# State-space layer with a mixture of experts: one bank for the scan's exponents, exponentials of the cumulated sizes broadcast from memory, chunk outputs in two banks in turn

**Trace summary.** One profiled execution on the slowest core, in us unless ns is written; L12 is line 12 of the kernel. 1 busy time (PEld: TensorE's weight loads), 2 busy tenths in 40 slices (PEclk: granted clock), 3 DMA queues, 4 the chain that ended last, 5 costly groups with the idle time before them and its releaser, 6 DMA issues.

```text
span 619.1 us, 10825 instructions
## 1 busy us (share of the span) xinstructions
PE 521.0 (84%) x3390; PEld 355.8 (57%) x3390; DVE 448.0 (72%) x1311; ACT 385.1 (62%) x609; POOL 347.8 (56%) x799
## 2 busy tenths in 40 slices
PE   0779357979989889989989989986996899999993
PEld 0558114646656656656656656664774577777773
DVE  5681508769879779779779779778775677777655
ACT  0773546765876876876876876884334565565652
POOL 5852004546656656656656656657866355555443
PEclk9996559989999999999999999997997999999998
DMA  9500000000000000000000000000601667666641
GB/s 249 115 2 7 13 6 2 1 20 3 19 20 3 19 19 4 19 20 3 19 20 3 19 20 3 18 19 3 156 18 40 140 154 173 157 146 146 160 109 51
DMA packets 35971, 32.69 MB, mean 53 GB/s; under 512 B 7131, under 2 KB 25356, under 8 KB 35915
## 3 DMA queue, kind: packets, MB, share of 16 engines
q1 hardware_dynamic: 34667, 31.53, 20.4%
q10 hardware_dynamic: 1248, 0.48, 0.3%
HBM read 23.05 MB, written 4.65 MB: 45 GB/s over the span
## 4 chain that ended last, share of the span: by engine, by line
PE 43%; DVE 25%; POOL 11%; ACT 10%; issue 9%; DMA 2%; SPq 1%; POOLq 0%; DVEq 0%; ACTq 0%
DVE xbc L986 10%; PE proj L1309 8%; PE proj L1363 8%; PE sx_bank L1390 5%; PE ys_bank L1291 4%; PE ys_bank L1390 4%; DVE st L887 3%; DVE LE L974 3%; POOL xn_tile L792 2%; ACT LE L570 2%; DVE Xdt L967 2%; ACT L570 2%; PE ys_bank L1282 1%; PE tail_bank L1247 1%; DVE mv L890 1%
## 5 line engine op out<-in xcount | busy, mean ns | idle before, releaser
L986 DVE SCALAR_TENSOR_TENSOR xbc<-proj,cw,xbc 128x1021 f32<-128x1021 f32 (+2 forms) x90 | 115.0, 1278 | 13.3 <-ACT xbc L581 11.9
L1309 PE MATMUL proj<-xT_all,w_in 128*128 128x512 f32 x180 | 93.5, 644 | 15.8 <-DVE xbc L986 15.2
L773 POOL TENSOR_TENSOR Xw<-Xdt,dec_all 128x256 f32<-128x256 f32 x56 | 34.4, 614 | 125.6 <-DVE Xdt L967 125.6
L570 ACT ACTIVATE LE<-exp_bank 128x1024 f32<-128x1024 f32 x64 | 65.6, 1024 | 23.4 <-PE exp_bank L1262 23.2
L644 ACT ACTIVATE exp_bank<-proj,b 128x512 f32<-128x512 f32 x64 | 42.4, 663 | 48.5 <-PE proj L1363 37.3
L766 POOL TENSOR_TENSOR LE<-LE,xbc 128x512 f32<-128x512 f32 x56 | 71.3, 1273 | 0.0
L1363 PE MATMUL proj<-xT_all,w 128*128 128x512 f32 x128 | 64.0, 599 | 1.8 <-ACT exp_bank L644 1.7
L581 ACT ACTIVATE xbc<-proj,cb,cw 128x1024 f32<-128x1024 f32 x30 | 36.2, 1205 | 39.7 <-PE proj L1309 39.7
L1309 PEld LDWEIGHTS proj<-xT_all,w_in 128*128 128x128 f32 x180 | 32.8, 199 | 45.9 <-issue 24.8
L1291 PE MATMUL ys_bank<-LE,Xdt 128*64 128x128 f32 x512 | 52.6, 290 | 0.3 <-DVE gbuf L1000 0.3
L994 DVE TENSOR_TENSOR St<-ys_bank,Sd 128x256 f32<-128x256 f32 x48 | 20.2, 421 | 42.1 <-PE ys_bank L1291 35.9
(11 more groups left out here) (210 smaller groups left out, 1297.5 us busy)
## 6 DMA issues: line engine op xcount, KB each, us to landing
zs<-gates SPq DMA_DIRECT2D x16, 512.0 KB, 5.7
LE<-gates SPq DMA_DIRECT2D x16, 512.0 KB, 6.5
x_all<-in_u SPq DMA_DIRECT2D x16, 256.0 KB, 5.7
x_all<-on SPq DMA_DIRECT2D x16, 256.0 KB, 2.3
out_dram<-LE SPq DMA_DIRECT2D x15, 256.0 KB, 2.4
csl<-cs_rows SPq DMA_DIRECT2D x48, 4.0 KB
w<-in_W SPq DMA_DIRECT2D x2, 256.0 KB
w_in<-in_in_proj_w ACTq DMA_DIRECT2D x1, 386.0 KB, 4.2
```

The lines of the kernel that those rows point to most:

```text
L570: nc.scalar.activation(LE[:, k % TPS, :, :], exp_bank[:, :, :], ACT.Exp).then_inc(S["exp_done"], 1)
L986: nc.vector.scalar_tensor_tensor(y, seq_cols[pair_of(s, JOBS.index(c))][:, 0:SEQ - late], cw[:, c, i:i + 1], y, ALU.mult, ALU.add).then_in ...
L1309: last = mm(seq_pair[pair_of(s, k)][:, m, :], w_in[:, col:col + P], xT_all[:, at:at + MW], start=True, stop=True)
```

**Timings so far.**

| what | value |
|---|---|
| time, median of 3 runs | 620.7 us (618.57 to 620.8) |
| the profiled execution | 621.33 us, its span 619.1 us |
| busy over the span: PE, DVE, ACT, POOL | 84%, 72%, 62%, 56% |
| busy in 218 to 276 us (58 us of projection and scan) | PE 52.29, DVE 46.15, ACT 43.85, POOL 37.26 us |
| busy in 334 to 392 us (58 us of the same) | PE 51.64, DVE 46.40, ACT 41.74, POOL 38.41 us |
| DMA share in these two | 0.05 and 0.03 |
| mean granted TensorE clock | 0.947, and 1.00 in these two stretches |

**Task.**

```python
# layer 1: x + layernorm(scan_block(layernorm(x))); layer 2: x + layernorm(experts(layernorm(x)))
zxbcdt = u @ in_proj_w                      # z, x, B, C, dt
xBC = silu(causal_conv1d(xBC, conv_w, conv_b))          # 4 taps
dt = softplus(dt + dt_bias);  A = -exp(A_log)
X = x * dt[..., None];  A_cum = cumsum(dt * A, -1)      # in each chunk, for each of 4 heads
L = exp(where(l >= s, A_cum[l] - A_cum[s], -inf))
scores = einsum('bcln,bcsn->bcls', C, B)
Y_diag = einsum('bhcls,bcshp->bclhp', scores[:, None] * L, X)
states = einsum('bcln,bhcl,bclhp->bchpn', B, exp(A_cum[..., -1:] - A_cum), X)   # then carried from chunk to chunk
Y_off = einsum('bcln,bchpn,bhcl->bclhp', C, states, exp(A_cum))
y = Y_diag + Y_off + D_param * x
g = y * silu(z);  g = g * rsqrt(mean(g * g) + eps) * norm_w
out = g @ out_proj_w                        # then top-2 of 8 experts and a shared one
```

**Change tried.**

- Bank 0 of `exp_bank` now holds the differences, and bank 1 is one of two banks for the chunks' output and state, in turn with `ys_bank` (`ys_of`); the last sequence uses `ys_bank` alone. TensorE waits for VectorE's reading of the chunk before the last, not of the last one.
- The exponentials of the cumulated sizes are computed once for all chunks (`e_first`, 128x256), written to memory, and broadcast by DMA to 128 partitions of `LE`, half a sequence ahead in each load. The product with `first3` is gone, and ScalarE's exponential of a chunk has 512 columns instead of 1024.
- The mask is part of the product of the differences: rows of `csl` and `csr` that were zero hold a triangle of ones and the mask. The first 15 rows hold other things, so that a small product over 14 columns of each head stays for them.
- GpSimd fills `csl` and `csr` among the casts in place of zeroing them at the start. `STEPS` has another order.

```diff
...
     WEIGH = 8
+    NSIZE = 3 + 3 * H
...
         maskb = sb("maskb", [P, P], bf16)
-        first3 = sb("first3", [P, P], bf16)
         csl = sb("csl", [P, TPS, P], bf16)
...
         tri = le_flat[:, 14 * TN:14 * TN + P]
+        e_first = le_flat[:, 15 * TN:16 * TN]
         mask_f = le_flat[:, 16 * TN:16 * TN + P]
...
         turn_bank = [sx_bank, ys_bank]
+        def ys_of(T):
+
+            return exp_bank[:, 1, :] if T % 2 and T < NT - TPS else ys_bank[:, :]
+
         hbuf = [exp_bank[:, k, :] for k in range(2)]
...
+        e_rows = nc.dram_tensor("e_rows", (1, NT * H * P), f32, kind="Internal").ap()
         cs_rows = nc.dram_tensor("cs_rows", (3, NT * H * P), bf16, kind="Internal").ap()
...
-        names = """started first_consts consts consts_cast zeroed fixed_in rows_out
+        names = """started first_consts consts consts_cast zeroed fixed_in rows_out e_out
             p0_chain p0_newton p0_tr p0_evac p0_dt pre_exp pre_dve pre_pe
...
         S = {n: sem(n) for n in names}
+        e_in = [sem(f"e_in{k}") for k in range(2)]
         cs_in = [sem(f"cs_in{k}") for k in range(2)]
...
             ('chunk', 0), ('conv', 0),
-            ('chunk', 1), ('conv', 1), ('state', 0), ('square', 1), ('exp', 4), ('conv', 2), ('sum', 1),
-            ('chunk', 2), ('outproj', 1), ('ms', 1), ('chain', 1), ('exp', 5), ('job', 1), ('conv', 3), ('exp', 6),
-            ('newton', 1), ('state', 1), ('conv', 4), ('exp', 7), ('apply', 1), ('conv', 5),
-            ('chunk', 3), ('state', 2), ('silu', 0), ('job', 4), ('back', 0), ('state', 3), ('gate', 0), ('job', 2),
-            ('chunk', 4), ('exp', 8), ('x1', 1), ('conv', 6), ('outproj', 0), ('square', 0), ('conv', 7),
-            ('chunk', 5), ('silu', 1), ('sum', 0), ('conv', 8), ('exp', 9), ('state', 4), ('ms', 0), ('chain', 0),
-            ('job', 3),
-            ('chunk', 6), ('conv', 9), ('exp', 10), ('conv', 10), ('logits', 0), ('conv', 11), ('newton', 0),
-            ('state', 5), ('silu', 2),
-            ('chunk', 7), ('apply', 0), ('job', 5), ('x1', 0), ('state', 6), ('silu', 3), ('back', 1), ('exp', 11),
-            ('state', 7), ('logits', 1), ('gate', 1),
+            ('chunk', 1), ('square', 1), ('outproj', 1), ('conv', 1), ('conv', 2), ('state', 0), ('exp', 4),
+            ('sum', 1),
+            ('chunk', 2), ('exp', 5), ('ms', 1), ('chain', 1), ('job', 1), ('conv', 3), ('conv', 4), ('exp', 6),
+            ('newton', 1), ('state', 1), ('exp', 7), ('apply', 1), ('conv', 5), ('exp', 8),
+            ('chunk', 3), ('silu', 0), ('state', 2), ('job', 4), ('state', 3), ('job', 2), ('gate', 0),
+            ('chunk', 4), ('back', 0), ('conv', 6), ('square', 0),
+            ('chunk', 5), ('x1', 1), ('exp', 9), ('conv', 7), ('state', 4), ('silu', 1), ('sum', 0), ('outproj', 0),
+            ('ms', 0), ('conv', 8), ('chain', 0), ('job', 3),
+            ('chunk', 6), ('exp', 10), ('conv', 9), ('conv', 10), ('newton', 0), ('logits', 0), ('conv', 11),
+            ('apply', 0), ('state', 5),
+            ('chunk', 7), ('silu', 3), ('job', 5), ('state', 6), ('back', 1), ('silu', 2), ('exp', 11), ('state', 7),
+            ('gate', 1), ('x1', 0), ('logits', 1),
         ]
...
-            sp.wait_ge(S["consts_cast"], 1)
+            sp.wait_ge(S["consts_cast"], 4)
             for j in range(TPS):
...
                              csp[:, k, :].rearrange("p (a l) -> p a l", a=2)).then_inc(S["rows_out"], 16)
+            sp.wait_ge(S["pre_exp"], 6)
+            sp.dma_start(e_rows[0, :].rearrange("(a r l) -> r a l", a=2, l=P),
+                         e_first.rearrange("p (a l) -> p a l", a=2)).then_inc(S["e_out"], 16)
             sp.wait_ge(S["rows_out"], 48)
+            sp.wait_ge(S["e_out"], 16)
...
+            def load_e(s, half):
+
+                HT = TPS // 2
+                lo = 1 - half
+                at = (s * TPS + half * HT + lo) * (H * P)
+                src = e_rows[:, at:at + (HT - lo) * H * P].rearrange("o (t n) -> o t n", n=H * P)
+                sp.dma_start(LE[:, half * HT + lo:(half + 1) * HT, 0, :], src.to_broadcast([P, HT - lo, H * P])
+                             ).then_inc(e_in[half], 16)
+
             load_rows(0, 0)
             load_rows(0, 1)
+            sp.wait_ge(S["p0_tr"], NM)
+            sp.wait_ge(S["consts_cast"], 7)
+            sp.wait_ge(S["fixed_in"], 16 * (TPS + 1))
+            load_e(0, 0)
+            load_e(0, 1)
...
                         load_rows(s + 1, half)
+                    elif what == "state" and proj and k % (TPS // 2) == TPS // 2 - 1:
+                        half = k // (TPS // 2)
+                        sp.wait_ge(S["c_done"], s * TPS + k + 1)
+                        sp.wait_ge(e_in[half], (s + 1) * 16)
+                        load_e(s + 1, half)
...
                                          ).then_inc(S["pre_exp"], 1)
+                if k == 4:
+                    act.wait_ge(S["pre_dve"], 14)
+                    nc.scalar.activation(e_first, tail_bank[:, 0:TN], ACT.Exp).then_inc(S["pre_exp"], 1)
...
                         wait(act, "c_done", (s - 1) * TPS + k + 1)
-                        nc.scalar.activation(LE[:, k % TPS, :, :], exp_bank[:, :, :], ACT.Exp).then_inc(S["exp_done"], 1)
+                        nc.scalar.activation(LE[:, k % TPS, 1, :], exp_bank[:, 0, :], ACT.Exp).then_inc(S["exp_done"], 1)
                     elif what == "chunk":
...
                     wait(act, "hg_done", g * NPAIR + j - 1)
+                    if g == 0 and j == 1:
+                        act.wait_ge(S["y_done"], NT - TPS)
                     nc.scalar.activation(hbuf[j % 2], src[:, :], ACT.Gelu, bias=b1[:, j:j + 1]
...
             nc.gpsimd.memset(hs[:, :, :], 0.0).then_inc(S["zeroed"], 1)
-            nc.gpsimd.memset(csl[:, :, :], 0.0).then_inc(S["zeroed"], 1)
-            nc.gpsimd.memset(csr[:, :, :], 0.0).then_inc(S["zeroed"], 1)
-            nc.gpsimd.memset(first3[:, :], 0.0).then_inc(S["zeroed"], 1)
-            pool.wait_ge(S["zeroed"], 7)
+            pool.wait_ge(S["zeroed"], 4)
...
                 pool.wait_ge(S["consts"], 16 * len(loads))
+                nc.gpsimd.tensor_copy(maskb[:, :], mask_f).then_inc(S["consts_cast"], 1)
+                nc.gpsimd.tensor_copy(csr[:, :, :].rearrange("p t (h l) -> p (t h) l", h=H),
+                                      mask_f.unsqueeze(1).to_broadcast([P, TPS * H, P])).then_inc(S["consts_cast"], 1)
+                nc.gpsimd.tensor_copy(csl[:, :, :], tri.unsqueeze(1).to_broadcast([P, TPS, P])).then_inc(S["consts_cast"], 1)
                 nc.gpsimd.tensor_copy(fixed[0:3 + 3 * H, :], rows_f[0:3 + 3 * H, :]).then_inc(S["consts_cast"], 1)
-                nc.gpsimd.tensor_copy(first3[0:3, :], rows_f[0:3, H * P:H * P + P]).then_inc(S["consts_cast"], 1)
                 nc.gpsimd.tensor_copy(identb[:, :], ident[:, :]).then_inc(S["consts_cast"], 1)
-                nc.gpsimd.tensor_copy(maskb[:, :], mask_f).then_inc(S["consts_cast"], 1)
                 for c in range(2):
...
-                            pool.wait_ge(S["exp_done"], T + 1)
+                            half = k // (TPS // 2)
+                            if k == 1 or k == TPS // 2:
+                                pool.wait_ge(e_in[half], (s + 1) * 16)
                             pool.wait_ge(S["xbc_ready"], (s + 1) * NCONV)
...
                         if k == 0:
-                            nc.vector.tensor_copy(St[:, 0, :], ys_bank[:, INTER:2 * INTER]).then_inc(S["s_ready"], 1)
+                            nc.vector.tensor_copy(St[:, 0, :], ys_of(T)[:, INTER:2 * INTER]).then_inc(S["s_ready"], 1)
                         elif k < TPS - 1:
                             dve.wait_ge(S["sd_done"], s * (TPS - 2) + k)
-                            nc.vector.tensor_tensor(St[:, k % 2, :], ys_bank[:, INTER:2 * INTER], Sd[:, :], ALU.add
+                            nc.vector.tensor_tensor(St[:, k % 2, :], ys_of(T)[:, INTER:2 * INTER], Sd[:, :], ALU.add
                                                     ).then_inc(S["s_ready"], 1)
...
                                 gbuf[:, c, tile_of(k)], xbc[:, par, c, tile_of(k)], dskip[:, c:c + 1],
-                                ys_bank[:, c * P:(c + 1) * P], ALU.mult, ALU.add)
+                                ys_of(T)[:, c * P:(c + 1) * P], ALU.mult, ALU.add)
                         last.then_inc(S["y_done"], 1)
...
                 if k == 4:
-                    pe.wait_ge(S["consts_cast"], 6)
+                    pe.wait_ge(S["consts_cast"], 7)
                     pe.wait_ge(S["fixed_in"], 16 * (TPS + 1))
...
                         wait(pe, "exp_done", T)
-                        mm(exp_bank[:, 0, :], first3[:, :], csr[:, j, :], start=True, stop=True)
-                        mm(exp_bank[:, 1, :], csl[:, j, :], csr[:, j, :], start=True, stop=False)
-                        mm(exp_bank[:, 1, :].rearrange("p (h l) -> p h l", h=H), identb[:, :],
-                           maskb[:, :].unsqueeze(1).to_broadcast([P, H, P]),
```

(9 more changed lines are left out.)

**Outcome.** Run time stayed within half a per cent, down by 0.42%.

The changed kernel takes 617.7 us (median of 22 runs, 613.43 to 621.17), beside 620.65 us for the kernel before. The ratio is 0.9958, with a 95% interval of 0.9943 to 0.9974. The forecast was 605 us, with a range of 592 to 615. The profiled execution took 617.03 us, its span 615.2 us.

The account below looks back on a forecast made before the run. The prediction took a chain of waits through TensorE and VectorE as the bound, TensorE the tighter. Half of 23 us (products) plus 11 us (bank waits) gave 17 us: 620.7 - 17 + 1 is 605 us, range 592 to 615.

Parts of the forecast that it names:

- TensorE is the tighter of TensorE and VectorE: In the projection-and-scan stretch, TensorE, busy nine tenths of the time, was taken as tighter than VectorE, busy about eight tenths.
- 0.38 us saved for each of some 60 chunks: TensorE's exponent products: one 512-column product and most of another removed per chunk, 23 us over about 60 chunks.
- the small product that stays: TensorE's mask product per chunk, 56 columns instead of 512, estimated at 0.03 to 0.05 us instead of 0.22.
- The half: Share of TensorE's saving and the bank waits counted as reaching the end: of 23 plus 11 us, 17 us.
- The bank waits: TensorE's waits for VectorE's reads of the old output bank: 1.6 us a sequence, up to 11 us in seven, removed.
- ScalarE's shorter exponential: ScalarE's 1.02 us exponential roughly halves, but ScalarE was held to be seldom last; no separate gain was counted.
- The new order of steps as neutral: The changed list of steps was taken to cost and gain nothing.
- The broadcasts might come late, 640 us: Exponentials' 1 MB DMA, estimated 13 us, might lose another 5 us a sequence, adding 35 us; slower had chance 0.08.
- One microsecond more at the start: At the start, the exponentials' trip to memory and back and GpSimd's longer fills were to add about 1 us.

**Why the forecast of 605 us was wrong, and why the change gave 0.42%.**

The main cause: the projection-and-scan round of 46 us is set by chains of dependent steps that pass from engine to engine, and of the eight chunks whose exponents TensorE now makes more cheaply, the chain holds one. TensorE lost 2.72 us of work a round (41.60 to 38.88 us busy), and the round became 0.65 us shorter (46.34 to 45.69). With TensorE's products put back and all else as changed, the round took 46.08 us: 2.90 us of work were worth 0.39 us, one chunk's 0.41. In the profiled executions six whole rounds gained 3.7 us and the stretch between the first two gating products of VectorE 1.6, a gain that goes with the new order of steps; the last scan gave back 3.6; the first 110 us were 2.3 us shorter, which is within what they vary by.

Point by point:

- **That TensorE is the tighter of TensorE and VectorE, read from busy shares of nine and eight tenths.** Wrong, and VectorE is not the limit either. Shortening VectorE's gating product by some 2 us a round left the round as it was (45.71 us), as VectorE then waited for TensorE. Shortening a chain of tiny steps on GpSimd, the least busy engine, took 1.4 us off each round and gave 609.9 us. The Trainium skill, page "Perfetto Trace Analysis", section "Identifying the Most-Contended Engine", warns that matmul busy share is not a good measure of how close TensorE is to its limit, and tells to optimize the engine with the highest occupancy first. The warning fits this case: at 41.60 us busy of 46.34, 2.72 us less brought 0.65. The advice, taken alone, does not: here the engine at 29.80 of 45.69 us paid more than those at 38.88 and 37.75.
- **0.38 us saved for each of some 60 chunks, of which half was to count.** This is the step that failed. The size of the saving was about right: TensorE's busy time fell by 22 us over the span, 0.34 us a chunk (the small product that stays, put at 0.03 to 0.05 us, takes 0.19 where it stands in the chain). The half was a guess; the chain read over a whole round gives one chunk in eight, and the measured 0.39 us a round make 2.7 us in seven rounds, where half of 23 us had been counted.
- **The bank waits, 1.6 us a round, up to 11 us.** Mis-sized: with one bank again in the changed kernel the round took 45.97 us, so the second bank is worth 0.28 us. That makes 2 us in seven rounds.
- **ScalarE's shorter exponential does not matter.** Not settled by a run of its own. The chain before does hold two exponentials in a round (0.88 and 0.90 us), against the reading that ScalarE is seldom last. But the 0.39 us of TensorE's products and the 0.28 us of the second bank already make the round's 0.65, so little is left for it, if these parts add up.
- **The new order of steps as neutral.** Wrong for the whole kernel, though nearly right for a round at full clock (46.27 us with the order alone, 46.34 before). Its gain comes once: the piece between the first and the second gating product took 24.1 and 24.6 us in the two kernels with the old order, and 20.0 to 22.7 in the nine with the new one. Put alone into the kernel before, it gave 619.1 us, a ratio of 0.9964 (0.9945 to 0.9983), about as much as the whole change. The rest of the change with the old order took 621.6 us, no gain (1.0013, 0.9983 to 1.0043): at full clock its rounds were as short, 45.68 us, but in others TensorE's granted clock was 0.96 and they took 46.8 and 47.1 us.
- **The broadcasts might come late, 640 us.** They did not. 1 MB landed in 5.5 us against my estimate of 13, and in the rounds nothing waited for a DMA.
- **One microsecond more at the start.** Not seen; the first 110 us or so vary by 3.3 us between profiled executions of kernels with the same work there.

What nothing in the forecast held is TensorE's clock. The profile's clock has two levels, 1.2 and 2.4 GHz, so a mean tells the time at the lower one: the median mean clock is 0.945 for the kernel before and 0.937 for the changed one, thus an estimated 68 us of 619 and 78 us of 615 at the lower level (twice what is missing to 1, times the span). The three kernels with TensorE's full work (before, before with the new order, changed with the products put back) have 0.945 to 0.950, all others 0.930 to 0.941. Why is open.

In the last scan, where the clock of the changed kernel stood at 0.50 from 420 to 430 us, 3.6 us of the 5.3 gained before it were given back (50.65 us after 47.01). It takes the new order and the lighter work together: with the old order and the rest of the change the stretch took 47.30 us, with the new order alone 48.25, with the change and TensorE's products put back 47.83. The clock was higher in these three (0.93, 0.96 and 0.96, after 0.83), so the traces don't separate it from the waits. Against the clock as the main part speaks that with one bank the stretch had a clock of 0.90, and took 50.59 us all the same. Putting TensorE's work back in the last sequence alone did not lift the clock to 1.00 (0.78, 0.50, 0.50 from 415 to 430 us), and the stretch took 50.1 us. What makes the 3.6 us stays open.

The single edits don't add up in the kernel's time, though they nearly do in a round. Undoing any one of three parts (TensorE's relief, the second bank, the order) loses the whole 3 us. They lose it in different places: in the profiled executions, with TensorE's products back, the time to the first gating product was 6.0 us more, the rounds 1.2 us more and the last scan 2.8 us less; with the old order back it was 2.5 us more, 7.2 us more and 3.4 us less. And the rounds have near-equal chains: shortening a convolution tap that is in the chain by about a microsecond shortened one half of the round by 0.68 us, and the other half grew by 0.72 us, as TensorE then waited for ScalarE's copy and the row of work ahead of it.

**What to carry to other kernels.**

Follow the chain of waits over one whole period before you multiply a saving by a count, and count how often the changed instruction stands in it; busy shares of 90% and 80% said nothing of what a relief was worth here. Then look for the path that ends just behind: a saving is capped by the distance to it. Of the reliefs tried here, GpSimd's chain of small steps in the chain of waits paid most, 1.4 us of the 2.2 taken out of it. When work gets lighter, compare the granted clock and the length of every stretch too, the end of the kernel included.

**What was not expected of the hardware.**

Less work made the kernel slower. With one convolution tap on VectorE shortened off the chain, the time was 623.8 us instead of 617.7, and TensorE's granted clock differs: from 155 to 405 us of the changed kernel it was 1.00, here it was 0.57, 0.50, 0.50 and 0.72 in the four microseconds from 245 us on, with more such falls later. Two windows of 5 us of that run, across the end of this fall and behind it:

```profile
247.00:252.00 5.00, 4.43 (x24) 2.62 (x21) 3.62 (x7) 1.90 (x4) 0.96 (x2) 0.84 0.43 161
252.00:257.00 5.00, 4.54 (x43) 3.77 (x43) 5.00 (x9) 4.94 (x6) 5.00 (x6) 1.00 0.12 45
```

A little earlier TensorE had stood idle for 2.15 us, waiting for GpSimd's product (1.17 us at that place in the changed kernel, at full clock). Behind that wait each group of four matmul records took 0.64 to 0.69 us, where the changed kernel has 0.39 to 0.44:

```profile
244.87 0.93 PE L1319 MATMUL exp_bank<-Xw,Btok 128*128 128x256 f32 x2 [2.15 <-POOL Xw L810]
245.73 0.69 PE L1328 MATMUL exp_bank<-LE,Xdt 128*64 128x128 f32 x4
246.21 0.64 PE L1328 MATMUL exp_bank<-LE,St 128*64 128x128 f32 x4
```

The longer idle time and the lower clock stand side by side here; that the one makes the other was not tested. The Trainium skill, page "TensorE: Matmul & The Clock Gate", Part 1: The HAM clock gate, says that the throttled state is the default and that activity releases it, and gives 1.2 and 2.4 GHz for the two states. The trace agrees in that stretches of 5 us show 0.50 at the lowest and 1.00 at the highest.
